# A macaron block on eight cores: new order of work on every engine, new PSUM homes, low parts in pieces of 512 columns

### What does this kernel compute?

```python
def ffn(x):                      # x is normalised first
    x_prev = shift x by one token, zero first
    xr = mu_r * x + (1 - mu_r) * x_prev
    xk = mu_k * x + (1 - mu_k) * x_prev
    return sigmoid(xr @ W_r) * (square(relu(xk @ W_k)) @ W_v)

def attention(x):                # x is normalised first; 16 heads of 16 channels
    q, k, v = (x @ W).reshape(N, S, 16, 16), heads in front, for each W
    energy = einsum('nahd,nbhd->nab', q, k)        # 16x16 a sequence, summed over tokens
    out = einsum('nab,nbsd->nasd', softmax(energy / 4), v)
    return out.reshape(N, S, 256) @ Wo + bo        # head-major reshape

x = x + 0.5 * ffn(layernorm(x))
x = x + attention(layernorm(x))
x = x + 0.5 * ffn(layernorm(x))
```

### Which lines change?

Every step list is ordered anew, and so is the table of PSUM homes. The number of products is kept: each large one still has its three terms. Low parts of the mixed inputs, the activation and the heads are made in pieces of 128x512 rather than 128x1024, and the heads' low part is made by GpSimd rather than VectorE. Where VectorE adds the FFN's output to the stream, the gated product is written over the v product in PSUM and read from there. The softmax's spread goes from VectorE to ScalarE; some scales, roundings, one relu and two squares go from ScalarE to VectorE, some normalisations the other way. The relu has a tile of its own. The identity is built on the core, not loaded; the weight of r is asked for ahead of the second sequence. TensorE starts with 28 idle products rather than 18, and 4 rather than 8 later. The last pass has its third part of v in ps_d. A table `NATIVE` of products in one term is empty. Cut to its core:

```diff
+TURNS = {
+    "act_low": {"pool": (0, 1, 2, 3, 8, 9, 10, 11), "dve": (4, 5, 6, 7, 12, 13, 14, 15)},
...
+    "heads_low": {"pool": range(8)},
+    "mix_low_k": {"dve": (0, 1, 14, 15), "pool": range(2, 14)},
+    "mix_low_r": {"pool": range(16)},
+    "add_ffn": {"dve": (0, 1, 4, 5, 10, 11, 14, 15, 16), "pool": (2, 3, 6, 7, 8, 9, 12, 13)},
+    "scale_k": {"act": (0, 1, 2, 3, 6, 7, 8, 9, 12, 13), "dve": (4, 5, 10, 11, 14, 15)},
+    "scale_r": {"act": (0, 1, 2, 3, 6, 7, 8, 9, 10, 11), "dve": (4, 5, 12, 13, 14, 15)},
+    "spread": {"act": range(4)},
+    "square": {"dve": (0, 2), "act": (1, 3, 4, 5, 6, 7)},
+    "relu": {"act": range(7), "dve": (7,)},
+    "w_low": {"pool": (1, 0, 3, 4), "dve": (2,)},
+    "zf": {"dve": (0, 6, 10, 11, 12, 15), "act": (1, 2, 3, 4, 5, 7, 8, 9, 13, 14)},
+    "za": {"dve": (0, 3, 5), "act": (1, 2, 4, 6, 7)},
...
+        def mix_low(eng, q, j, c):
             s = q % 2
-            eng.wait_ge(*mixed_h[j].at(q))
-            eng.tensor_tensor(mix_l[s][j][:, :, :], mix[s][j][:, :, :], mix_h[s][j][:, :, :].bitcast(F32),
-                              ALU.subtract).then_inc(mixed_l[j][MIX_LOW_BY[j][q]].sem, 1)
-
-        def act_low(eng, q):
-
+            eng.wait_ge(*mixed_h[j].at(q, c))
+            if q >= 2 and q - 2 not in NATIVE[j]:
+                eng.wait_ge(*(k_done if j == "k" else r_done).at(q - 2))
+            eng.tensor_tensor(mix_l[s][j][:, c, :], mix[s][j][:, c, :], mix_h[s][j][:, c, :].bitcast(F32),
+                              ALU.subtract).then_inc(mixed_l[j].sem(q, c), 1)
...
+        def heads_low(eng, b, c):
+            eng.wait_ge(*heads_t_h_made.at(b))
             if b >= 1:
+                eng.wait_ge(*o_done.at(b - 1, 1))
+            eng.tensor_tensor(heads_t_l[:, c, :], heads_t[:, c, :], heads_t_h[:, c, :].bitcast(F32),
+                              ALU.subtract).then_inc(heads_t_l_made.sem(b, c), 1)
...
-            warm(18)
-            pe.wait_ge(constants_in.sem, 16)
-            turn_f(0, 0); turn_f(0, 1); warm(8); k_high(0, 0); k_high(0, 1); turn_f(1, 0); turn_f(1, 1); k_low(0)
-            r_high(0, 0); r_high(0, 1); r_low(0); v_high(0, 0); v_high(0, 1); v_low(0, 0); v_low(0, 1); k_high(1, 0)
...
+            warm(28)
+            pe.wait_ge(ident_made, 1)
+            turn_f(0, 0); turn_f(0, 1); warm(4); k_high(0, 0); k_high(0, 1); k_low(0); turn_f(1, 0); turn_f(1, 1)
+            r_high(0, 0); r_high(0, 1); v_high(0, 0); r_low(0); v_high(0, 1); v_low(0, 0); v_low(0, 1); k_high(1, 0)
+            k_high(1, 1); r_high(1, 0); k_low(1); r_high(1, 1); r_low(1); turn_f(2, 0); turn_f(2, 1); v_high(1, 0)
...
-            split_high("fk"); normalize_f(0, 0); split_high("fv"); split_high("fr"); scale(0, "k", 0); scale(0, "k", 1)
-            split_high("k"); mix_high(0, "k", 0); mix_high(0, "k", 1); scale(0, "r", 0); scale(0, "r", 1); split_high("o")
-            mix_high(0, "r", 0); scale(1, "k", 0); mix_high(0, "r", 1); scale(1, "k", 1); relu(0); scale(1, "r", 0)
...
+            split_high("fk"); normalize_f(0, 1); scale(0, "k", 0); scale(0, "k", 1); scale(0, "r", 0)
+            scale(0, "r", 1); split_high("fv"); smalls("1", 1); mix_high(0, "k", 0); mix_high(0, "k", 1)
+            normalize_f(1, 0); normalize_f(1, 1); relu(0); square_high(0); scale(1, "k", 0); scale(1, "r", 0)
...
+            def make_spread(b):
+                act.wait_ge(*inv_made.at(b))
+                act.activation(spread[:, :, :], prob[:, :].unsqueeze(1).to_broadcast([H, GROUP, H]), ACT.Copy,
+                               scale=inv_sum[:, 0:1]).then_inc(spread_made.sem(b), 1)
...
             def apply_gate(q, h):
-                tiles = PARTS[q][h]
+
+                part = PARTS[q][h]
                 dve.wait_ge(*gate_made.at(q))
-                dve.wait_ge(*v_done.at(q, min(h, 1) + 1))
-                ps = PSUM["v", q][0]
-                part = gate[q % 2][:, tiles, :]
-                dve.scalar_tensor_tensor(out=part, in0=part, scalar=1.0, in1=tok(ps)[:, tiles, :],
-                                         op0=ALU.add, op1=ALU.mult).then_inc(gated.sem, 1)
+                dve.wait_ge(*v_done.at(q, h))
+                v = v_part(q, part)
+                g = gate[q % 2][:, part, :]
+                dve.scalar_tensor_tensor(out=(v if added.engine(q, h) == "dve" else g), in0=g, scalar=1.0, in1=v,
+                                         op0=ALU.add, op1=ALU.mult).then_inc(gated.sem(q, h), 1)
+
+            def add_ffn(q, h):
+                part = PARTS[q][h]
+                stream = res[FFNS[q][1]][:, part, :]
+                dve.wait_ge(*gated.at(q, h))
+                dve.tensor_tensor(stream, v_part(q, part), stream, ALU.add).then_inc(added.sem(q, h), 1)
...
+            pool.memset(blank[:, :], 0.0).then_inc(blank_set, 1)
+            pool.memset(ident[:, :], 1.0).then_inc(ones_set, 1)
+            pool.wait_ge(ones_set, 1)
+            pool.affine_select(ident[:, :], ident[:, :], [[-1, P]], ALU.is_equal, 0.0, base=0,
+                               channel_multiplier=1).then_inc(ident_made, 1)
+            pool.wait_ge(halves_set, 1)
+            root("1", 0); one_less_mu(); split_low(pool, "fr"); split_low(pool, "fk"); root("1", 1)
+            mix_low(pool, 0, "r", 0); mix_low(pool, 0, "r", 1); act_low(pool, 0, 0); act_low(pool, 0, 1); root("1", 2)
```

More of the change, by code:

```diff
@@ L38 @@
[L38 to L55 removed]
+NATIVE = {"k": (), "r": (), "v": ()}
@@ new lines, with __init__, engine, sem @@
+WEIGHTS = ("fk", "fr", "fv", "k", "o")
+class Signal:
+    def __init__(self, sems, turns, per, steps):
+        self.sems, self.turns, self.per, self.steps = sems, turns, per, steps
+    def engine(self, i, k=0):
+        return next(e for e, pieces in self.turns.items() if i * self.per + k in pieces)
+    def sem(self, i, k=0):
+        return self.sems[self.engine(i, k)]
+    def at(self, i, k=0, step=None):
+        e = self.engine(i, k)
+        return self.sems[e], self.turns[e].index(i * self.per + k) * self.steps + (self.steps if step is None else step)
+    def both(self, i):
+        last = {}
+        for k in range(self.per):
+            e, (sem, count) = self.engine(i, k), self.at(i, k)
+            last[e] = (sem, max(count, last[e][1] if e in last else 0))
+        return list(last.values())
@@ L80, in sb, with semaphore, signal @@
             return ctx.enter_context(nc.sbuf_tensor(name, shape, dt))
[L82 to L89, removed]
+        def semaphore(name):
+            return ctx.enter_context(nc.semaphore(name))
+        def signal(name, per=1, steps=1):
+            return Signal({e: semaphore(f"{name}_{e}") for e in TURNS[name]}, TURNS[name], per, steps)
+        ident = sb("ident", [P, P])
+        constants = sb("constants", [P, P + H])
+        same_d = constants[:, 0:P].rearrange("p (d a) -> p d a", a=H)
+        head_of = constants[:, P:P + H]
         mu = sb("mu", [P, 2, N])
@@ L95, in macaron @@
         raw, WH, WL = {}, {}, {}
-        for w in ("fk", "fr", "fv", "k", "o"):
+        for w in WEIGHTS:
             raw[w] = sb(f"w_{w}", [P, N, C])
@@ L103, in macaron @@
         res = [sb(f"res{b}", [P, T, C]) for b in range(B)]
[L106 to L112, removed]
+        NORMS = [(n, b) for n in ("1", "a", "2") for b in range(B)]
+        stats_of = {n: sb(f"stats{n[0]}{n[1]}", [P, T, 6]) for n in NORMS}
+        mean_var = {n: sb(f"mean_var{n[0]}{n[1]}", [P, T, 2]) for n in NORMS}
+        var = {n: sb(f"var{n[0]}{n[1]}", [P, T]) for n in NORMS}
+        neg_mean = {n: sb(f"neg_mean{n[0]}{n[1]}", [P, T]) for n in NORMS}
+        rstd = {n: sb(f"rstd{n[0]}{n[1]}", [P, T]) for n in NORMS}
+        shift = {n: sb(f"shift{n[0]}{n[1]}", [P, T]) for n in NORMS}
         z_f = [sb(f"z_f{s}", [P, T, C]) for s in range(2)]
@@ L176, in macaron @@
[L176 to L183, removed]
@@ new lines, in v_tile, with v_part @@
+        def v_tile(q, t):
+            return d_high[:, 0, :] if (q, t) == (2 * B - 1, T - 1) else tok(PSUM["v", q][0])[:, t, :]
+        def v_part(q, part):
+            tiles = range(T)[part]
+            if len(tiles) == 1:
+                return v_tile(q, tiles[0]).unsqueeze(1)
+            return tok(PSUM["v", q][0])[:, part, :]
+        d_low, d_high = (ps_d[:, h * S:(h + 1) * S].rearrange("p (n c) -> p n c", n=N) for h in range(2))
+        constants_in, mu_in_done, bo_in_done = semaphore("constants_in"), semaphore("mu_in_done"), semaphore("bo_in_done")
@@ new lines, in macaron @@
+        weight_in = {w: semaphore(f"weight_in_{w}") for w in WEIGHTS + ("q", "v")}
+        x_in = [[semaphore(f"x_in{b}{h}") for h in range(2)] for b in range(B)]
+        x_stored = semaphore("x_stored")
+        halves_set, blank_set, ones_set = semaphore("halves_set"), semaphore("blank_set"), semaphore("ones_set")
+        ident_made, mu_made = semaphore("ident_made"), semaphore("mu_made")
+        w_high_made, w_low_made = signal("w_high"), signal("w_low")
+        stat, moment, smalls_made = signal("stat", 2), signal("moment"), signal("smalls")
```

(202 more changed lines are left out.)

740 lines of the change are left out of this document (409 added, 331 removed).

### What does the profiler show before the change?

How to read it: one execution, slowest core, us unless ns; L and a number is a source line. 1 busy time by engine, 2 the same in 40 slices (tenths; PEclk the granted TensorE clock), 3 DMA queues, 4 the chain that set the end, 5 groups by cost and what they waited for, 6 DMA issues and landing times.

```text
span 169.8 us, 3560 instructions; the slowest of 8 cores (164.7 to 169.8 us)
## 1 busy us (share of the span) xinstructions
PE 145.7 (86%) x1016; PEld 133.9 (79%) x1016; DVE 137.0 (81%) x289; ACT 97.6 (57%) x162; POOL 85.5 (50%) x62
## 2 busy tenths in 40 slices
PE   6618777939999889999999994999988998999980
PEld 6608666829998779999998974999978997889970
DVE  0459999999599963995689899777889788979974
ACT  3127649970886875631086880379751559767820
POOL 0026929942399799745053397040791206807350
PEclk9985899995999999999999999999999999999998
DMA  4799200000000000000000000000120000000225
GB/s 144 165 335 268 80 0 6 0 0 0 4 0 0 4 0 4 0 4 0 2 0 4 2 0 0 4 0 0 55 73 1 2 4 0 0 0 4 86 99 185
DMA packets 5825, 6.52 MB, mean 38 GB/s; under 512 B 560, under 2 KB 4912, under 8 KB 5808
## 3 DMA queue, kind: packets, MB, share of 16 engines
q1 hardware_dynamic: 5248, 5.90, 11.1%
q10 hardware_dynamic: 560, 0.40, 0.9%
HBM read 4.20 MB, written 2.10 MB: 37 GB/s over the span
## 4 chain that ended last, share of the span: by engine, by line
PE 56%; DVE 18%; issue 11%; DMA 6%; ACT 3%; POOL 1%; SPq 1%; DVEq 0%; ACTq 0%; POOLq 0%
PE ps_d L382 6%; DMA w_fv<-in_f_wv 6%; PE ps_b L312 6%; PE ps_d L326 6%; PE ps_a L312 5%; PE ps_b L320 5%; PE ps_c L312 5%; PE ps_c L320 4%; PE ps_a L320 4%; DVE spread L752 4%; PE ps_b L446 3%; DVE z_f L676 3%; DVE z_a L676 2%; PE ps_b L289 2%; DVE gate L710 2%
## 5 line engine op out<-in xcount | busy, mean ns | idle before, releaser
L256 POOL TENSOR_TENSOR res<-res,gate 128x512 f32<-128x512 f32 x9 | 13.2, 1471 | 18.3 <-DVE gate L710 18.3
L834 POOL TENSOR_TENSOR rstd<-var,minus_half 128x4 f32<-128x4 f32 x8 | 8.5, 1067 | 26.6 <-DVE var L672 26.6
L676 DVE TENSOR_SCALAR z_f<-res,neg_mean,rstd 128x256 f32<-128x256 f32 x22 | 17.9, 861 | 0.8 <-POOL rstd L834 0.7
L663 DVE BATCH_NORM_STATS2 stats<-res 128x6 f32<-128x256 f32 x32 | 11.8, 414 | 5.7 <-DMA res<-in_x 5.0
L843 POOL TENSOR_TENSOR res<-res,bo_all 128x1024 f32<-128x1024 f32 x4 | 9.9, 2484 | 7.2 <-DVE z_a L676 4.6
L231 POOL TENSOR_TENSOR mix0k_l<-mix0k,mix0k_h 128x1024 fp32r<-128x1024 f32 x4 | 9.6, 2410 | 7.1 <-ACT mix0k_h L543 7.1
L382 PE MATMUL ps_d<-z_a 128*128 128x256 f32 (+1 forms) x64 | 11.2, 328 | 0.1
L289 PE MATMUL ps_a<-constants,z_f 128*128 128x128 f32 x32 | 6.5, 317 | 5.5 <-ACT z_f L507 4.1
L238 POOL TENSOR_TENSOR act_l<-act_k,act_h 128x1024 fp32r<-128x1024 f32 x4 | 11.2, 2792 | 0.0
L382 PEld LDWEIGHTS ps_d<-z_a 128*128 128x128 f32 x64 | 10.0, 191 | 1.1 <-issue 0.3
L570 ACT ACTIVATE gate<-ps_a 128x1024 f32<-128x1024 f32 x5 | 5.1, 1027 | 9.8 <-PE ps_a L320 9.8
(11 more groups left out here) (205 smaller groups left out, 531.0 us busy)
## 6 DMA issues: line engine op xcount, KB each, us to landing
res<-in_x SPq DMA_DIRECT2D x7, 256.0 KB, 8.6
out<-res SPq DMA_DIRECT2D x7, 256.0 KB, 2.2
res<-in_x ACTq DMA_DIRECT2D x1, 256.0 KB, 3.6
w_fk<-in_f_wk SPq DMA_DIRECT2D x1, 256.0 KB, 5.9
w_fr<-in_f_wr SPq DMA_DIRECT2D x1, 256.0 KB, 9.6
w_fv<-in_f_wv SPq DMA_DIRECT2D x1, 256.0 KB, 9.8
w_k<-in_wk SPq DMA_DIRECT2D x1, 256.0 KB, 8.0
wq_d<-in_wq SPq DMA_DIRECT2D x1, 256.0 KB, 8.4
```

Source lines behind the costliest of these rows:

```text
L256: eng.tensor_tensor(stream, stream, gate[q % 2][:, part, :], ALU.add).then_inc(added[ADD_BY[2 * q + h]].sem, 1)
L663: dve.bn_stats(stats_of[n, b][:, t, :], res[b][:, t, :]).then_inc(stat[n].sem, 1)
L676: dve.tensor_scalar(z[:, t, :], res[b][:, t, :], neg_mean[n, b][:, t:t + 1], rstd[n, b][:, t:t + 1], ALU.add, ALU.mult).then_inc(made.sem, 1)
L834: pool.tensor_tensor(rstd[n, b][:, :], var[n, b][:, :], minus_half[:, :], ALU.pow).then_inc(rstd_made[n].sem, 1)
```

### What were the times without the change?

| | before |
|---|---|
| time, median of 3 runs (lowest, highest) | 169.6 us (169.43, 170.7) |
| span of the profiled execution (slowest core), cores from 164.7 us | 169.8 us |
| TensorE (PE) busy | 145.7 us, 86%, 1016 matmuls |
| VectorE (DVE) busy | 137.0 us, 81% |
| ScalarE (ACT) busy | 97.6 us, 57% |
| GpSimd (POOL) busy | 85.5 us, 50% |
| longest waits of PE in the records | 4.1 us for the first ACT z_f, 2.7 us in 3 waits for DVE spread, 2.6 us for DVE gate |

### What was expected?

TensorE, busy for 145.7 of 169.8 us, was taken to set the time. Start 2.5, low parts 1, spread 2 and relief 1, less 1 for the clock, gave 5.5 us off 169.6: 164.1 us, range 160.0 to 168.6.

### Did it help?

The changed kernel takes 156.1 us (median of 4 runs, 155.5 to 156.4) against 170.2 us: a ratio of 0.916, 95% interval 0.911 to 0.920, 14 us faster.

The account below looks back on a forecast made before the run.

Parts of the forecast that it names:

- the relief of VectorE: Between passes: VectorE loses the heads' low parts and some FFN normalisations, gains scales; closes 1 to 2 us of gaps.
- The start, 2 to 3 us sooner: Before the first k product: w_fv's rounding behind the scales and identity built on the core; 2.5 us taken.
- The spread, 2 us: Softmax's spread, 1.65 us each on VectorE, takes an estimated third on ScalarE; about 2 us of waits go.
- Low parts in halves, 1 us: GpSimd's low part of 1024 columns, 2.39 us, on the chain at 25.25 us: halves win about 1 us.
- 1 us given back to the clock: From 12 to 24 us, granted 0.74 of full speed: an earlier start may only meet that clock earlier; 1 us deducted.
- GpSimd late with the heads' low parts, the slower case: Output products of all four sequences: TensorE held 1.5 us each, start's gains lost to clock; 172 us, slower chance 0.11.
- The tail keeps its length: From 155 us, TensorE busy 9.73 of 15 us: the chain of gate, add and store stays; no gain counted.

### Why was the prediction wrong?

It said 164.1 us, range 160.0 to 168.6, and 156.1 was measured. The direction was right; the gain was 14.1 us rather than 5.5.

**Main cause.** VectorE's steps out of SBUF had been waiting for long GpSimd steps (an estimated 21.5 us by its groups), and since VectorE's list feeds all others, its lateness left TensorE idle: 12.4 us between the first k product and the last product, 9.8 us of it in waits that the records put down to VectorE; after the change 0.15 us are left. Runs show that 5.5 to 7.0 of the 14.1 us hang on these overlaps alone: eight waits in GpSimd's list, and nothing else, made the kernel before 5.5 us faster (ratio 0.966, 0.960 to 0.972), and taking the change's own six waits out made the changed kernel 7.0 us slower (163.1 us; the normalised tile from 0.41 to 0.81 us). Part of that is the clock: in the kernel before, TensorE's granted clock fell to 0.50 behind its 2.6 us wait for a gated product, where sixteen products took 3.39 rather than 1.92 us; with GpSimd held back the wait is 0.5 to 0.6 us and the clock does not fall there. The rest belongs to the new orders, PSUM homes and division of steps together with the three changed forms (low parts in halves, the spread on ScalarE, VectorE's add out of PSUM). That is by subtraction: from 164.7 us (before with GpSimd held) to 156.1 us, 8.6 us; no run took the orders, the homes or the division by themselves, and which of them gives it stays open. The parts aren't independent: the three forms alone gave the kernel before 4 us (ratio 0.977) and, undone together, cost the changed kernel 10.7.

**The step that failed: the relief of VectorE, sized at 1 to 2 us.** The prediction took 0.86 us for a normalised tile as what that tile costs and looked only at how many move. The median was 0.41 us and the longest 2.5 us; the rest was waiting for GpSimd. It also had the number wrong: it let VectorE normalise 9 halves for the FFN rather than 11, while the change's table leaves it 6 there (12 tiles rather than 22) and 3 rather than 4 for attention (6 tiles rather than 8). Nothing in it expected the waits in GpSimd's list to do anything. With the waits for the spread and the low part it had 4 us of TensorE's idle middle won, where 12.3 us went.

**The start, 2 to 3 us sooner: mis-sized.** On the slowest core it was 0.9 us (18.0 to 17.14 us). The load of w_fv, the FFN's weight of v, did leave the chain, but the first input took its place: it landed at 7.5 us, and ScalarE scaled r and rounded w_fv ahead of the mix for k. On the four cores where the input comes early the first k product starts at 14.3 to 15.3 us, against 16.0 to 18.1 us over the cores of before. The metric is the slowest core, so the late input sets it.

**The spread, 2 us: about right.** On ScalarE it took 0.40 us, and put back alone on VectorE it cost 2.9 us (158.9 us).

**Low parts in halves, 1 us: not contradicted, and not shown.** With them put back to 1,024 columns alone the kernel took 156.9 us, 0.8 us more, with intervals that overlap.

**1 us given back to the clock: too little.** Before, the low clock was over when the first k product started (granted 0.99 from 18 to 24 us); after, it lay on the first products (0.56 from 17.1 to 24 us), and the twelve products of the first k pass took 5.46 us against 2.77 us in the next pass, 2.7 us more. The 12 to 24 us window that the prediction read, 0.74, mixed both levels. It did not see that the kernel before loses some 1.5 us to a second fall of the clock at 38 to 42 us, which the change takes away. So the net price of the clock came near the 1 us given back, by luck.

**GpSimd late with the heads' low parts, the slower case: did not come.** GpSimd is busy 9.7 us longer, and on the slowest core PE's records hold no wait for it after the first idle product. **The tail keeps its length: nearly**, 5.4 to 4.7 us.

### What carries over to other kernels?

Compare the mean of a VectorE group with its median and with the same shape elsewhere: where they differ, look at what GpSimd does at that moment, and price the step without it. If GpSimd's result isn't urgent, a wait that starts its long step behind VectorE's short ones can be worth more than moving work; here eight of them brought 3.4%. Price relief of an engine that feeds all others by the idle time of the bounding engine, and test changed forms together as well as singly, as slack hides each alone. A wait of TensorE can cost more than its length where the granted clock falls behind it. And where a start hangs on a first load, look at the core on which that load lands last.

### What did the runs show of the hardware?

A VectorE step as small as 16x128 out of SBUF takes 0.27 us alone and up to 2.50 us when a GpSimd step of 128x1024 starts at the same moment (98.3 us in the kernel before with GpSimd held back); two short tiles behind one another lost once to each of two GpSimd steps in a row, since the next one starts (33.48 us) before the second tile does (33.59 us). The add with both inputs in SBUF was lengthened as the normalisation was (0.69 to 1.34 us), while the attention's adds, with an operand in PSUM, kept 0.69 us. The overlap costs by the length of the step that is met: with low parts of 512 columns, one spread still took 2.40 us, since the bias's add of GpSimd (128x1024, 2.4 us) was kept. A wait of TensorE of 2.6 us stands on all eight cores of the kernel before; on six of them the granted clock fell during it or within 10 us of its end, on the other two it did not.
